# The expert stage of a fused mixture-of-experts network: two experts at a time as tiles of the array

**Trace summary.** One profiled execution on the slowest core, in us unless ns is written; L12 is line 12 of the kernel. 1 busy time (PEld: TensorE's weight loads), 2 busy tenths in 40 slices (PEclk: granted clock), 3 DMA queues, 4 the chain that ended last, 5 costly groups with the idle time before them and its releaser, 6 DMA issues. The chain is left out here.

```text
span 3040.5 us, 44908 instructions
## 1 busy us (share of the span) xinstructions
PE 2718.6 (89%) x13486; PEld 1712.8 (56%) x13486; DVE 1947.3 (64%) x5471; ACT 1345.0 (44%) x3140; POOL 1600.9 (53%) x1006
## 2 busy tenths in 40 slices
PE   2796999999999999999974936999999999999998
PEld 2673556565666566656643623655555555555565
DVE  4002466666666666666662427788888888888863
ACT  0002766666666666666642512333333333333332
POOL 0001044455554444555554068877777777777731
PEclk9997999999999999999986967999999999999999
DMA  5470000000000000000003622222222222222210
GB/s 230 166 276 27 4 12 15 15 13 14 13 11 10 10 9 9 6 8 7 4 4 98 196 55 58 61 60 59 60 60 59 60 60 61 60 59 66 73 49 29
DMA packets 191472, 163.10 MB, mean 54 GB/s; under 512 B 114486, under 2 KB 178823, under 8 KB 183866
## 3 DMA queue, kind: packets, MB, share of 16 engines
q1 hardware_dynamic: 60090, 130.94, 12.2%
q0 software_dynamic: 114688, 23.11, 5.4%
q10 hardware_dynamic: 16640, 8.39, 0.9%
HBM read 128.46 MB, written 36.28 MB: 54 GB/s over the span
## 5 line engine op out<-in xcount | busy, mean ns | idle before, releaser
L1598 POOL DMA_INDIRECT s_gathered<-scratch_y,s_slots x256 | 567.7, 2218 | 54.2 <-issue 51.4
L678 POOL DMA_INDIRECT scratch_buf<-xf,slot_i x256 | 554.6, 2166 | 75.3 <-issue 75.3
L1805 ACT ACTIVATE s_silu<-s_gate_ps 128x388 f32<-128x388 f32 x512 | 252.1, 492 | 625.9 <-PE s_gate_ps L1706 625.1
L1711 PE MATMUL s_up_ps<-s_x_expert,tok 128*128 128x388 f32 x1024 | 418.2, 490 | 12.1 <-POOL s_x_expert L1607 12.1
L1706 PE MATMUL s_gate_ps<-s_xgT,tok 128*128 128x388 f32 x1024 | 428.0, 500 | 0.4
L1719 PE MATMUL s_moe_ps<-s_hidden,wd 128*128 128x388 f32 x1024 | 418.7, 491 | 0.0
L1974 DVE TENSOR_TENSOR s_hidden<-s_silu,s_up_ps 128x388 f32<-128x388 f32 x512 | 282.0, 555 | 212.9 <-PE s_up_ps L1711 194.9
L1169 DVE TENSOR_REDUCE minus_maxima<-scores 97x4 f32<-97x772 f32 x256 | 246.5, 963 | 238.9 <-PE scores L775 227.9
L775 PE MATMUL scores<-k,q 128*97 128x386 f32 x1024 | 377.1, 490 | 0.0
L1010 ACT ACTIVATE probs_rows<-scores,minus_maxima 97x193 f32<-97x193 f32 x1024 | 345.8, 427 | 46.5 <-DVE minus_maxima L1169 46.4
L1017 ACT ACTIVATE probs<-scores 97x776 f32<-97x776 f32 x256 | 209.2, 817 | 255.0 <-PE scores L789 254.0
(11 more groups left out here) (324 smaller groups left out, 4111.6 us busy)
## 6 DMA issues: line engine op xcount, KB each, us to landing
s_w_all<-scratch_buf SPq DMA_DIRECT2D x32, 1552.0 KB, 6.2
patches<-in_xpat SPq DMA_DIRECT2D x16, 2432.0 KB, 9.1
scratch_buf<-zrow SPq DMA_DIRECT2D x8, 1024.0 KB, 27.5
x_rows<-scratch_buf SPq DMA_DIRECT2D x16, 512.0 KB, 4.4
scratch_y<-x_out ACTq DMA_DIRECT2D x16, 512.0 KB, 6.3
scratch_buf<-xf,slot_i POOLq DMA_INDIRECT x256, 5.1
x_w<-in_w SPq DMA_DIRECT2D x16, 256.0 KB, 6.3
s_gathered<-scratch_y,s_slots POOLq DMA_INDIRECT x256, 6.5
```

The costliest lines, as they stand in the source:

```text
L678: nc.gpsimd.indirect_dma_start(out=d["buf1"], out_offset=bass.IndirectOffsetOnAxis(ap=sli[:, n:n + 1], axis=0), in_=xf[:, n % TILES, :], i ...
L1598: nc.gpsimd.indirect_dma_start(out=ga2[p][:, n, :], out_offset=None, in_=d["y1"], in_offset=bass.IndirectOffsetOnAxis(ap=sl2[p][:, n:n + 1 ...
L1711: T.matmul(u_ps[c][:, 0:COLS], lhsT=m.tok[:, at:at + 128], rhs=xe[e % NX][:, :], start=True, stop=True).then_inc(up_mm, 1)
L1805: A.activation(sg[k % 2][:, :], g_ps[k % 2][:, 0:COLS], ACT.Silu).then_inc(sg_ready, 1)
```

**Timings so far.**

| | before |
| --- | --- |
| median of 3 runs | 3042.88 us |
| the profiled execution | 3042.28 us |
| its span in the profile | 3040.5 us |
| PE busy over the span | 2718.6 us (89%) |
| DVE / ACT / POOL busy | 1947.3 / 1345.0 / 1600.9 us |
| first load of the expert phase | issued at 1638.9 us |
| first instruction of the layer phase | at 1769.5 us |

**Task.**

```python
buf = jnp.zeros((E, CAP, d), dtype=xf.dtype).at[flat_e, pos].set(x_pairs, mode='drop')
h = jax.nn.silu(jnp.einsum('ecd,edh->ech', buf, w1)) * jnp.einsum('ecd,edh->ech', buf, w3)
y = jnp.einsum('ech,ehd->ecd', h, w2)
```

**Modification.** Pairs of experts share the array. For gate and up, the weights of expert x of a pair (x is 0 or 1) go to columns 64x to 64x+63, so that the hidden features of the pair come out on all 128 partitions; for down, the pair's hidden features and weights lie on partitions 64x to 64x+63, and each half of the array's rows multiplies one expert, into a PSUM tile of its own. Transposes of the next round stand between a round's gate-and-up and down products. ScalarE and VectorE each copy one pair's transposed rows, and each copy half of the outputs; Silu is one function of ScalarE for a pair, and VectorE multiplies once for a pair. There are four load buffers in place of two. A partition takes two neighbouring slots of 512 B, so that descriptors of rows and outputs have 1 KB. The loops are unrolled. The core of the diff (semaphores and the vector part cut):

```diff
+        rows = [sb(f"x_rows{p}", [128, WAYS, 2, HID]) for p in range(BUFS)]
+        w13 = [sb(f"x_w13_{p}", [128, WAYS, 2 * EH]) for p in range(BUFS)]
+        w2 = [sb(f"x_w2_{p}", [2 * EH, 2, HID]) for p in range(BUFS)]
         ys = [sb(f"x_out{p}", [128, WAYS, 2, HID]) for p in two]
+        xT = [sb(f"x_rows_T{n}", [128, 2, CAP]) for n in two]
+        sg = [sb(f"x_silu{n}", [2 * EH, CAP]) for n in two]
+        hh = [sb(f"x_hidden{n}", [2 * EH, CAP]) for n in two]
...
+        tps = [own.enter_context(nc.psum_tensor(f"x_turn_ps{n}", [128, 2, CAP], F32)) for n in two]
+        gps = [own.enter_context(nc.psum_tensor(f"x_gu_ps{n}", [128, 2, CAP], F32)) for n in two]
+        yps = [[own.enter_context(nc.psum_tensor(f"x_y_ps{p}{x}", [128, 2, 2, HID], F32)) for x in two] for p in two]
...
+        def slots_of(t, r):
+            return t[WAYS * CAP * r:WAYS * CAP * r + WAYS * CAP, :].rearrange("(n p a) c -> p n a c", n=WAYS, p=128)
...
+            for r in range(N):
+                p = r % BUFS
+                if r >= BUFS:
+                    sp.wait_ge(y_mm, r - BUFS + 1)
+                sp.dma_start(rows[p][:, :, :, :], slots_of(d["buf1"], r)).then_inc(loaded[p], 16)
+                sp.dma_start(w13[p][:, :, :], d["w13"][WAYS * r:WAYS * r + WAYS, :, :].rearrange("n k c -> k n c")
                              ).then_inc(loaded[p], 16)
+                sp.dma_start(w2[p][:, :, :], d["w2"][WAYS * r:WAYS * r + WAYS, :, :].rearrange("(q x) k c -> (x k) q c", x=2)
                              ).then_inc(loaded[p], 16)
...
+            def turn(r):
+                p = r % BUFS
+                pe.wait_ge(loaded[p], 48 * (r // BUFS) + 48)
+                if r >= 1:
+                    pe.wait_ge(xa_ready, r)
+                    pe.wait_ge(xd_ready, r)
+                for q in two:
+                    for x in two:
+                        for a in two:
+                            last = T.transpose(tps[q][:, x, 128 * a:128 * a + 128], rows[p][:, 2 * q + x, a, :], ident)
+                    last.then_inc(t_mm, 1)
+
+            def gate_up(r):
+                for q in two:
+                    pe.wait_ge((xa_ready, xd_ready)[q], r + 1)
+                    if r >= 1:
+                        pe.wait_ge(h_ready, 2 * r + q - 1)
+                    for k in two:
+                        for x in two:
+                            last = T.matmul(gps[q][EH * x:EH * x + EH, k, :],
+                                            lhsT=w13[r % BUFS][:, 2 * q + x, EH * k:EH * k + EH], rhs=xT[q][:, x, :],
+                                            start=True, stop=True, tile_position=(0, EH * x))
+                    last.then_inc(gu_mm, 1)
+
+            def down(r):
+                if r >= 2:
+                    pe.wait_ge(ya_ready, r - 1)
+                    pe.wait_ge(yd_ready, r - 1)
+                for q in two:
+                    pe.wait_ge(h_ready, 2 * r + q + 1)
+                    for a in two:
+                        for x in two:
+                            k = slice(EH * x, EH * x + EH)
+                            last = T.matmul(yps[r % 2][x][:, q, a, :], lhsT=hh[q][k, 128 * a:128 * a + 128],
+                                            rhs=w2[r % BUFS][k, q, :], start=True, stop=True, tile_position=(EH * x, 0))
+                last.then_inc(y_mm, 1)
+
+            turn(0)
+            for r in range(N):
+                gate_up(r)
+                if r + 1 < N:
+                    turn(r + 1)
+                down(r)
...
+            def turned(r):
+                act.wait_ge(t_mm, 2 * r + 1)
+                A.activation(xT[0][:, :, :], tps[0][:, :, :], ACT.Copy).then_inc(xa_ready, 1)
+
+            turned(0)
+            for r in range(N):
+                for q in two:
+                    act.wait_ge(gu_mm, 2 * r + q + 1)
+                    A.activation(sg[q][:, :], gps[q][:, 0, :], ACT.Silu).then_inc(sg_ready, 1)
+                if r + 1 < N:
+                    turned(r + 1)
+                act.wait_ge(y_mm, r + 1)
+                if r >= 2:
+                    act.wait_ge(stored[r % 2], 16 * (r // 2))
+                A.activation(ys[r % 2][:, 0::2, :, :], yps[r % 2][0][:, :, :, :], ACT.Copy).then_inc(ya_ready, 1)
+                act.wait_ge(ya_ready, r + 1)
+                act.wait_ge(yd_ready, r + 1)
+                act.dma_start(slots_of(d["y1"], r), ys[r % 2][:, :, :, :]).then_inc(stored[r % 2], 16)
```

More of the change, by code:

```diff
@@ L1345, in sem @@
             return ctx.enter_context(nc.semaphore("x_" + name))
-        WAYS = 4
-        ways, two = range(WAYS), range(2)
+        WAYS, BUFS = 4, 4
+        two = range(2)
         N = E1 // WAYS
         ident = cview(m, "ident")
-        rows = [sb(f"x_rows{p}", [128, WAYS, 2, HID]) for p in two]
-        w13 = [sb(f"x_w13_{p}", [128, WAYS, 2 * EH]) for p in two]
-        w2 = [sb(f"x_w2_{p}", [EH, WAYS, HID]) for p in two]
+        rows = [sb(f"x_rows{p}", [128, WAYS, 2, HID]) for p in range(BUFS)]
@@ L1361, in expert_phase @@
-        loaded, stored = [sem(f"loaded{p}") for p in two], [sem(f"stored{p}") for p in two]
+        xT = [sb(f"x_rows_T{n}", [128, 2, CAP]) for n in two]
[4 more added lines that the diff above has]
+        yps = [[own.enter_context(nc.psum_tensor(f"x_y_ps{p}{x}", [128, 2, 2, HID], F32)) for x in two] for p in two]
@@ L1362, in expert_phase @@
+        loaded, stored = [sem(f"loaded{p}") for p in range(BUFS)], [sem(f"stored{p}") for p in two]
         wgu_loaded = sem("wgu_loaded")
-        t_mm, xT_ready, gu_mm, th_ready = sem("t_mm"), sem("xT_ready"), sem("gu_mm"), sem("th_ready")
-        a_ready, h_ready, y_mm, y_ready = sem("a_ready"), sem("h_ready"), sem("y_mm"), sem("y_ready")
+        t_mm, xa_ready, xd_ready, gu_mm = sem("t_mm"), sem("xa_ready"), sem("xd_ready"), sem("gu_mm")
+        sg_ready, h_ready, y_mm = sem("sg_ready"), sem("h_ready"), sem("y_mm")
@@ L1365, in expert_phase @@
+        ya_ready, yd_ready = sem("ya_ready"), sem("yd_ready")
         block = own.enter_context(nc.Block())
+        def slots_of(t, r):
+            return t[WAYS * CAP * r:WAYS * CAP * r + WAYS * CAP, :].rearrange("(n p a) c -> p n a c", n=WAYS, p=128)
         @block.sync
         def _(sp):
[L1371 to L1380, removed]
+            for r in range(N):
[4 more added lines that the diff above has]
+                sp.dma_start(w13[p][:, :, :], d["w13"][WAYS * r:WAYS * r + WAYS, :, :].rearrange("n k c -> k n c")
@@ L1381, in load @@
                              ).then_inc(loaded[p], 16)
-                sp.dma_start(w2[p][:, :, :], d["w2"][bass.ds(r * WAYS - WAYS, WAYS), :, :].rearrange("n k c -> k n c")
+                sp.dma_start(w2[p][:, :, :], d["w2"][WAYS * r:WAYS * r + WAYS, :, :].rearrange("(q x) k c -> (x k) q c", x=2)
                              ).then_inc(loaded[p], 16)
-            load(1, 0)
-            load(2, 1)
-            sp.dma_start(m.tok[:, 0:E2 * 2 * EH2], d["wgu"].rearrange("p e c -> p (e c)")).then_inc(wgu_loaded, 16)
@@ L1389, in _ @@
[L1389 to L1393, removed]
+                if r == BUFS - 1:
+                    sp.dma_start(m.tok[:, 0:E2 * 2 * EH2], d["wgu"].rearrange("p e c -> p (e c)")).then_inc(wgu_loaded, 16)
             sp.wait_ge(wgu_loaded, 16)
@@ L1398, in _ @@
             T = nc.tensor
[L1399 to L1420, removed]
@@ L1424, in _ @@
             A = nc.scalar
[L1425 to L1441, removed]
+            def turned(r):
[15 more added lines that the diff above has]
+                act.dma_start(slots_of(d["y1"], r), ys[r % 2][:, :, :, :]).then_inc(stored[r % 2], 16)
             for p in two:
-                act.wait_ge(stored[p], 16 * (N // 2 + 1))
+                act.wait_ge(stored[p], 16 * (N // 2))
         @block.vector
@@ L1447, in _, with turned @@
             V = nc.vector
[L1448 to L1455, removed]
+            def turned(r):
+                dve.wait_ge(t_mm, 2 * r + 2)
+                V.tensor_copy(xT[1][:, :, :], tps[1][:, :, :]).then_inc(xd_ready, 1)
+            turned(0)
+            for r in range(N):
+                for q in two:
+                    dve.wait_ge(sg_ready, 2 * r + q + 1)
+                    V.tensor_tensor(hh[q][:, :], sg[q][:, :], gps[q][:, 1, :], ALU.mult).then_inc(h_ready, 1)
+                if r + 1 < N:
+                    turned(r + 1)
+                dve.wait_ge(y_mm, r + 1)
+                if r >= 2:
+                    dve.wait_ge(stored[r % 2], 16 * (r // 2))
+                V.tensor_copy(ys[r % 2][:, 1::2, :, :], yps[r % 2][1][:, :, :, :]).then_inc(yd_ready, 1)
 def layer_phase(nc, m, d, ctx):
```

**Predicted.** TensorE was taken to bound the expert stage, with DMA next: 16 rounds of about 5 us make 80, plus 16, so 96 us against 131, a gain of 35. Predicted 3008 us, 8 in 10 between 2996 and 3027.

**Effect.** Faster: a run takes 1.6% less time than it did.

The changed kernel takes 2996.16 us (median of 4 runs, 2990.53 to 2997.56) against 3043.14 us (median of 4, 3042.68 to 3044.4): 47 us less by the medians, and a ratio over the runs of 0.9841 with a 95% interval of 0.9824 to 0.9859. The gain lies in the expert phase. From its first load to the first instruction of the next phase it took 130.8 us (1638.91 to 1769.70) and takes 83.7 us (1640.05 to 1723.77). The layer phase behind it, to the end of the span, took 1270.8 us and takes 1272.0 us.

What follows compares the result with a forecast made beforehand.

Steps and rivals of the forecast that it cites:

- TensorE sets the pace of the phase: Expert stage: TensorE bounds it, 1638.9 to 1769.5 us, about 131 of 3043 us, at 7.67 us a round.
- Column tiles overlap: Gate and up: matmuls of two experts in different column halves overlap, from 3.67 to about 1.9 us a round.
- Half-height tiles overlap: Down: matmuls of two experts in different row halves overlap, from 2.14 to 1.1 us a round.
- 0.4 us a round for changing the tile shape: TensorE's round: switching tile shape adds some time, taking the sum from about 4.1 to 4.5 us.
- The stagger takes away the waits for the copies: TensorE's round: next transposes stand between gate and down, so 0.7 us of waits, above all for ScalarE's copies, go.
- Transfers then bind at 4.4 to 5 us: Loads and stores of a round: 5.3 us in 512 B descriptors, an estimated 4.4 to 5 with 1 KB ones.
- 16 us for the first load, the 2 MB weight load and the drain: Expert phase outside its sixteen rounds: these three add 16 us to the rounds' 80 us.
- TensorE's own 4.5 us: A round on TensorE: 1.09 transposes, 1.9 gate and up, 1.1 down, plus some for switching tile shape.

**Why the prediction was right in kind and short in size.**

The main cause of the measured 47 us is the overlap of the two experts' matmuls in different parts of the array. Gate and up of four experts took 3.60 us from start to start before and take 1.88 us; down went from about 2 us to 1.09. With everything else of the change kept and both experts put in the same tile, the round rose from 3.99 to 6.60 us and the kernel took 3029.0 us: 33 of the 47 us were gone. The other 14 are mostly waits of TensorE that the change took away: a round took 7.51 us on average before, and 6.60 in that run, with no wait.

- **TensorE sets the pace of the phase:** right. It is busy 39.0 of 40 us in the middle of the phase, and a round is the sum of its three parts, 1.02 + 1.88 + 1.09 = 3.99 us.
- **Column tiles overlap, read from eight 194-column attention matmuls that passed in the time of eight 97-column ones:** right. The two groups are not of a kind, for the 97-column ones are transposes; but at 3.60 us for sixteen instructions of 256 columns in one tile, eight of 194 would take an estimated 1.36 us, and they took 0.78. Forecast 1.9 us for gate and up, measured 1.88. The Trainium skill, "TensorEngine Tiling (Array Packing)", section Tiling Modes, Key Properties, says that different tiles can load weights and multiply in parallel; this trace agrees, 3.60 us to 1.88.
- **Half-height tiles overlap, for which the profile before had no row:** right. Forecast 1.1 us for down, measured 1.09; with both experts in the same rows it was 1.98.
- **0.4 us a round for changing the tile shape:** not there. The three parts follow each other without a wait, and the transposes take 1.02 us behind overlapping tiles and behind single ones. Gate and up and down are together 0.18 us longer than half of the 3.60 and 1.98 us that they took in the same tile; what makes up that 0.18 is open. The same page of the Trainium skill states that changing the tiling mode drains TensorE; no run here isolates such a drain.
- **The stagger takes away the waits for the copies:** right. TensorE has no such wait in a steady round. With the transposes put back behind down a round took 4.87 us and the phase 89.6 us in place of 83.7; the kernel's 3002.9 us are too near the 2996.2 to give the size by themselves.
- **Transfers then bind at 4.4 to 5 us, and a round takes about 5:** this is the step that failed. It took the share of busy DMA engines, 0.69 at 202 GB/s, for a fraction of what they can move, 293 GB/s, and with it 5.3 us a round in 512 B descriptors; no row priced the 1 KB descriptors behind the 4.4 to 5 us. (By the 1.44 MB of a round 293 GB/s make 4.9 us; the 7.67 us behind the 5.3 were one of the longer rounds.) The share is no such fraction: in the steady rounds after it stands at 1.08 with 360 GB/s, what rounds of 3.99 us ask for, and with the 512 B descriptors put back it stood at 1.14 with 344 GB/s. At that rate the 1.44 MB of a round need 4.2 us even in short descriptors. A round took 3.99 us in place of 5, which makes 16 us less in sixteen: 8 by this step, which raised the forecast from TensorE's own 4.5 us to 5, and 8 by the 0.4 for the tile shape and the rounding in that 4.5.
- **16 us for the first load, the 2 MB weight load and the drain:** too little by 4. Outside the sixteen rounds at 3.99 us the phase has 19.9 us: 5.05 to the first transposes, 1.8 for a first round at half clock (granted 0.50 from 1644 to 1648 us), 7.8 for a wait in the fifth round and the half clock behind it, and nearly all the rest at the end. The wait is the weight load's: issued at the end, it left no load to wait for in the middle, and the phase took 78.9 us in place of 83.7.

The kernel before already showed that the share is no fraction of what the transfers can do: a stretch of steady rounds stood above 1, at a higher rate than 293 GB/s (us, busy time of PE, PEld, DVE, ACT, POOL, PE clock, DMA share, GB/s):

```profile
1716.00:1720.00 4.00, 4.00 (x24) 2.83 (x23) 3.24 (x8) 2.02 (x6) 0.00 (x0) 1.00 1.07 319
```

At 319 GB/s a round's 1.44 MB take 4.5 us, the time that the forecast gave TensorE.

The errors in the round and in the loads partly cancel: 16 less and 4 more are the 12 us between the 35 us that were forecast and the 47 measured. The forecast time, 3008 us, was high by 12. Its range began at 2996, just where the median lies; two of the four runs were below it.

The four buffers are no gain of their own but the condition for the rest: with two, a load took 7.0 us to issue and land, only one was under way, transposes and down behind the wait ran at a granted clock of 0.50, and the kernel took 3090.3 us, 45 us more than the kernel before measured beside it.

**What to carry to other kernels.**

Where a matmul fills half of the array's columns or rows, two of them in different halves can nearly halve that stretch even in float32; check in the trace how the starts of such groups lie, for TensorE's busy share, 89% before and after, does not show it. A faster stretch needs its loads issued earlier in proportion: count the time from issue to landing against the new round, not the old one. Do not take the limit of the transfers from dividing a rate by a busy share, and read the highest GB/s of a stretch as what they can move at least: the kernel before reached 306 to 319 GB/s in its fullest stretches of steady rounds, and the same descriptors carried 344 when more was asked of them. And look for a large load with no hurry that sits among urgent ones.

**What the runs showed of the hardware that was not expected.**

The share of busy DMA engines passes 1 in the profile's stretches of 4 us in both kernels. In the changed one, while the 2 MB weight load is under way (columns as above):

```profile
1652.00:1656.00 4.00, 4.00 (x42) 2.89 (x44) 2.23 (x4) 1.96 (x4) 0.00 (x0) 1.00 1.16 401
```

Descriptors of 512 B carried 344 GB/s over 32 us, near the 360 GB/s of the changed kernel, whose rows and outputs have 1 KB and whose rounds ask for no more. With two buffers, each wait of 4 to 5.6 us was followed by transposes at about half speed, 1.90 us for 1.02 in twelve of fourteen rounds, so that a wait in this loop costs more than its length.
